# Token mix of a recurrent block: scaled copy on ScalarE and one fused pass on VectorE, in place of a difference and two fused passes

## The edit

Before, VectorE made y - y_prev for each block (once for both mixes, but twice for tile 0) and then, in two fused passes, mu times the difference plus y_prev. After, ScalarE writes mu*y into a ring (two slots, and from tile 1 on two more for xr), and VectorE adds (1-mu)*y_prev in one fused pass per mix; (1-mu) is computed once at the start. ScalarE now waits for the reload of y and for the pass that frees a slot of the ring; VectorE waits for ScalarE's product.

```diff
--- before.py
+++ after.py
@@ -85,7 +85,8 @@
         xbf = [sb("xbf0", [128, NB * N], BF16), sb("xbf1", [128, NB * N], BF16)]
         xra = sb("xra", [128, NB * N], BF16)
         y1a = sb("y1a", [128, NB * (N + 1)], F32)
-        dif = sb("dif", [128, 2 * N], F32)
+        muy = sb("muy", [128, 2 * N], F32)
+        omu = sb("omu", [128, 16], F32)
         zs = sb("zs", [128, 4 * N], BF16)
         zq = sb("zq", [128, NB * N], BF16)
         var = sb("var", [128, N], F32)
@@ -106,6 +107,7 @@
         kab = [sb("kab0", [128, NB * N], BF16), sb("kab1", [128, NB * N], BF16)]
         xrb = sb("xrb", [128, NB * N], BF16)
         rl = sb("rl", [128, 2 * N], F32)
+        muy2 = sb("muy2", [128, 2 * N], F32)
 
         bank = [es.enter_context(nc.psum_tensor(f"b{i}", [128, N], F32)) for i in range(6)]
         psm = es.enter_context(nc.psum_tensor("psm", [128, N], F32))
@@ -126,9 +128,10 @@
         s_msq, s_rs, s_zq = sem("msq"), sem("rs"), sem("zq_done")
         s_rl, s_kab, s_r = sem("rl_done"), sem("kab_done"), sem("r_done")
         s_xs, s_scan, s_var, s_sub, s_app = sem("xs"), sem("scan"), sem("var_done"), sem("sub"), sem("app")
-        s_dif, s_xk, s_xr, s_om = sem("dif_done"), sem("xk_mix"), sem("xr_mix"), sem("om")
+        s_myk, s_myr, s_xk, s_xr, s_om = sem("muy_k"), sem("muy_r"), sem("xk_mix"), sem("xr_mix"), sem("om")
         s_aff, s_car, s_z, s_zs, s_res = sem("aff"), sem("car"), sem("z_add"), sem("zs_done"), sem("res_add")
 
+        s_omu = sem("omu")
         block = es.enter_context(nc.Block())
 
         zx = wkb[:, :].bitcast(F32)
@@ -381,6 +384,26 @@
                     a.wait_ge(s_yo[t % 2][k // 4], 16 * (t // 2))
                 a.activation(out=blk(rb[t % 2], k), in_=bank[gidx % 6][:, :], func=AF.Sigmoid).then_inc(s_r, 1)
 
+            def muy_k(t, k):
+                a.wait_ge(s_y1[k], 16 * (t + 1))
+                if t == 1 and k < 2:
+                    a.wait_ge(s_xr, 8)
+                elif 8 * t + k >= 2:
+                    a.wait_ge(s_xk, 8 * t + k - 1)
+                a.activation(out=ring(muy, k, 2), in_=y1now(t, k), func=AF.Copy,
+                             scale=bpk[:, 32 + k:33 + k]).then_inc(s_myk, 1)
+
+            def muy_r(t, k):
+                a.wait_ge(s_y1[k], 16 * (t + 1))
+                if t == 0 and k < 2:
+                    a.wait_ge(s_xk, 8)
+                elif t == 1 and k < 2:
+                    a.wait_ge(s_scan, NU)
+                else:
+                    a.wait_ge(s_xr, 8 * t + k - 1)
+                a.activation(out=ring(muy2 if t else muy, k, 2), in_=y1now(t, k), func=AF.Copy,
+                             scale=bpk[:, 24 + k:25 + k]).then_inc(s_myr, 1)
+
             for s in range(END):
                 if s in Q_FIRST:
                     square_mean(Q_FIRST[s])
@@ -397,6 +420,13 @@
                             if i == 8:
                                 relu_square(8 * t + 7)
                             gate(8 * t + i - 8)
+                if NU - 15 <= s < NU - 7:
+                    muy_k(0, s - NU + 15)
+                if NU - 7 <= s < NU + 1:
+                    muy_r(0, s - NU + 7)
+                for t, k in MIX_AT.get(s, ()):
+                    muy_k(t, k)
+                    muy_r(t, k)
                 for q, p in SQ_AT.get(s, ()):
                     square(q, p)
                 if s in Q_FIRST:
@@ -406,6 +436,10 @@
         def _(v):
             v.wait_ge(s_bpk, 16)
             v.wait_ge(s_const, 4)
+
+            v.tensor_scalar(out=omu[:, :], in0=bpk[:, 24:40], scalar1=-1.0, scalar2=1.0,
+                            op0=ALU.mult, op1=ALU.add).then_inc(s_omu, 1)
+            v.wait_ge(s_omu, 1)
 
             def product(u):
                 b = 3 * (u % 2)
@@ -441,29 +475,26 @@
                 v.wait_ge(s_sub, 2 * q + h + 1)
                 v.tensor_tensor(out=z3(q, h), in0=z3(q, h), in1=rstd4, op=ALU.mult).then_inc(s_app, 1)
 
-            def difference(t, k, n):
-                v.wait_ge(s_y1[k], 16 * (t + 1))
-                v.tensor_tensor(out=ring(dif, n, 2), in0=y1now(t, k), in1=y1prev(t, k),
-                                op=ALU.subtract).then_inc(s_dif, 1)
-                v.wait_ge(s_dif, n + 1)
-
-            def mix_k(t, k, n):
+            def mix_k(t, k):
+                v.wait_ge(s_myk, 8 * t + k + 1)
                 if t < 2:
                     v.wait_ge(s_trio, 3 * UIDX[((5, 7)[t], NB - 1)] + 3)
                 else:
                     v.wait_ge(s_grp, 24 * (t - 2) + 8)
-                v.scalar_tensor_tensor(out=blk(xk[t % 2], k), in0=ring(dif, n, 2), scalar=bpk[:, 32 + k:33 + k],
-                                       in1=y1prev(t, k), op0=ALU.mult, op1=ALU.add).then_inc(s_xk, 1)
-
-            def mix_r(t, k, n):
+                v.scalar_tensor_tensor(out=blk(xk[t % 2], k), in0=y1prev(t, k), scalar=omu[:, 8 + k:9 + k],
+                                       in1=ring(muy, k, 2), op0=ALU.mult, op1=ALU.add).then_inc(s_xk, 1)
+
+            def mix_r(t, k):
+                v.wait_ge(s_myr, 8 * t + k + 1)
                 if t == 0:
                     v.wait_ge(s_trio, 3 * UIDX[(6, NB - 1)] + 3)
                 elif t == 1:
                     v.wait_ge(s_z, NU)
                 else:
                     v.wait_ge(s_grp, 24 * (t - 2) + 16)
-                v.scalar_tensor_tensor(out=blk(xr[t % 2], k), in0=ring(dif, n, 2), scalar=bpk[:, 24 + k:25 + k],
-                                       in1=y1prev(t, k), op0=ALU.mult, op1=ALU.add).then_inc(s_xr, 1)
+                v.scalar_tensor_tensor(out=blk(xr[t % 2], k), in0=y1prev(t, k), scalar=omu[:, k:k + 1],
+                                       in1=ring(muy2 if t else muy, k, 2), op0=ALU.mult,
+                                       op1=ALU.add).then_inc(s_xr, 1)
 
             def gated(t, k):
                 gidx = 24 * t + 16 + k
@@ -492,18 +523,12 @@
                 if s in Q_FOURTH:
                     scale(Q_FOURTH[s], 1)
                 if NU - 15 <= s < NU - 7:
-                    k = s - NU + 15
-                    difference(0, k, k)
-                    mix_k(0, k, k)
+                    mix_k(0, s - NU + 15)
                 if NU - 7 <= s < NU + 1:
-                    k = s - NU + 7
-                    difference(0, k, 8 + k)
-                    mix_r(0, k, 8 + k)
+                    mix_r(0, s - NU + 7)
                 for t, k in MIX_AT.get(s, ()):
-                    n = 8 * t + 8 + k
-                    difference(t, k, n)
-                    mix_k(t, k, n)
-                    mix_r(t, k, n)
+                    mix_k(t, k)
+                    mix_r(t, k)
 
         @block.tensor
         def _(p):
```

## The computation

```python
# x: (8, 4096, 1024) float32; all weights 1024 x 1024
g, v, d = x @ Wg + bg, x @ Wv + bv, x @ Wd + bd
a = 0.001 + 0.998 * sigmoid(d)
h = linear_scan(a, sigmoid(g) * tanh(v))        # h_t = a_t * h_(t-1) + s_t along the sequence
y = layernorm(x + h)
y_prev = shift(y)                               # one step back, zero at the start
xk = mu_k * y + (1 - mu_k) * y_prev
xr = mu_r * y + (1 - mu_r) * y_prev
out = sigmoid(xr @ W_r.T) * (square(relu(xk @ W_k.T)) @ W_v.T)
result = layernorm(y + out)
```

## The kernel as it stood

| | before |
|---|---|
| time, median of 3 runs | 769.79 us |
| profiled execution, its own time | 769.2 us |
| its span, slowest core (cores 760.7 to 767.6) | 767.6 us |
| TensorE (PE) busy | 710.1 us (93%) |
| VectorE (DVE) busy | 483.4 us (63%) |
| GpSimd (POOL) busy | 370.5 us (48%) |
| ScalarE (ACT) busy | 366.2 us (48%) |
| VectorE busy from 330 to 410 us | 72.2 of 80 us |
| TensorE busy in the same stretch | 76.3 of 80 us |

### One profiled run, no edit

The page is one execution under the profiler, slowest core; times in us unless marked ns, Lnnn a source line. Parts: engine busy times, 40 slices in busy tenths (PEclk is TensorE's granted clock), DMA queues, the critical chain, the costliest instruction groups (busy, mean ns, idle before and its releaser), DMA issues.

```text
span 767.6 us, 11381 instructions; the slowest of 8 cores (760.7 to 767.6 us)
## 1 busy us (share of the span) xinstructions
PE 710.1 (93%) x3199; PEld 320.4 (42%) x3264; DVE 483.4 (63%) x472; ACT 366.2 (48%) x528; POOL 370.5 (48%) x380
## 2 busy tenths in 40 slices
PE   0799999997998999998999999999999999999972
PEld 0344444443443444444444444444444444444420
DVE  0234334729473875798998987777678677764254
ACT  0344446572646464644555262645437163644621
POOL 8145667854484758466560623416060431616070
PEclk9999999998999999999999999999999999999995
DMA  8999328699557984151341501414050231402022
GB/s 144 150 167 159 81 51 135 123 188 201 167 119 165 231 216 162 42 164 42 97 165 56 161 4 70 151 55 166 1 196 25 110 110 56 165 1 111 0 111 109
DMA packets 36876, 88.87 MB, mean 116 GB/s; under 512 B 3536, under 2 KB 3536, under 8 KB 34768
## 3 DMA queue, kind: packets, MB, share of 16 engines
q1 hardware_dynamic: 29328, 67.17, 27.5%
q0 software_dynamic: 7488, 20.97, 18.3%
HBM read 75.55 MB, written 33.55 MB: 142 GB/s over the span
## 4 chain that ended last, share of the span: by engine, by line
PE 77%; DMA 9%; POOL 4%; issue 4%; DVE 3%; ACT 1%; DVEq 1%; POOLq 0%; ACTq 0%; SPq 0%
PE b L545 41%; PE b L521 32%; DMA wdb<-wd 4%; DMA y1d<-z 3%; PE psq L557 3%; DMA y1d<-wkb 2%; PE psm L554 1%; POOL zs L280 1%; POOL z L271 1%; POOL aa L261 1%; DVE z L442 1%; DVEq L76 1%; DVE sg L414 0%; ACT kab L374 0%; DVE z L426 0%
## 5 line engine op out<-in xcount | busy, mean ns | idle before, releaser
L426 DVE TENSOR_TENSOR_SCAN z<-aa,carry,sg 128x512 f32<-128x512 f32 x56 | 80.2, 1433 | 86.5 <-POOL carry L268 52.1
L521 PE MATMUL b<-xbf,wgb 128*128 128x512 bf16 x373 | 91.5, 384 | 24.0 <-DMA wdb<-wd 23.4
L271 POOL TENSOR_TENSOR z<-z,xres 128x512 f32<-128x512 f32 x56 | 104.1, 1858 | 16.1 <-POOL carry L268 11.0
L545 PE MATMUL b<-kab,wob 128*128 128x512 bf16 x503 | 111.3, 379 | 0.5
L521 PE MATMUL b<-xbf,wvb 128*128 128x512 bf16 x377 | 92.0, 385 | 6.7 <-DVE sg L414 6.3
L261 POOL TENSOR_SCALAR aa<-aa 128x512 f32<-128x512 f32 x64 | 44.6, 696 | 105.2 <-ACT aa L336 103.9
L286 POOL TENSOR_TENSOR r<-r,y1a 128x512 f32<-128x512 f32 x32 | 38.4, 1223 | 116.4 <-DVE r L473 116.4
L521 PE MATMUL b<-xbf,wdb 128*128 128x512 bf16 x380 | 91.3, 383 | 0.2
L286 POOL TENSOR_TENSOR r<-r,z 128x512 f32<-128x512 f32 x32 | 37.1, 1179 | 111.8 <-DVE r L473 111.7
L414 DVE TENSOR_TENSOR sg<-sg,b 128x512 f32<-128x512 f32 x64 | 43.6, 681 | 73.7 <-ACT b L333 73.7
L367 ACT ACTIVATE rl<-b 128x512 f32<-128x512 f32 x64 | 38.0, 595 | 89.9 <-PE b L545 84.0
(11 more groups left out here) (62 smaller groups left out, 1053.8 us busy)
## 6 DMA issues: line engine op xcount, KB each, us to landing
xres<-xt SPq DMA_DIRECT2D x64, 256.0 KB, 6.2
yt<-r SPq DMA_DIRECT2D x16, 1024.0 KB, 3.9
y1d<-z SPq DMA_DIRECT2D x14, 1024.0 KB, 6.1
z<-y1d SPq DMA_DIRECT2D x32, 256.5 KB, 5.7
y1a<-y1d SPq DMA_DIRECT2D x24, 256.5 KB, 5.6
xbf<-xt POOLq DMA_DIRECT2D x12, 512.0 KB, 12.3
wgb<-wg POOLq DMA_DIRECT2D x8, 256.0 KB, 34.6
wvb<-wv POOLq DMA_DIRECT2D x8, 256.0 KB, 35.8
```

The lines of the kernel that those rows point to most:

```text
L271: g.tensor_tensor(out=zb, in0=zb, in1=ring(xres, u, 4), op=ALU.add).then_inc(s_z, 1)
L426: v.tensor_tensor_scan(out=zcols(t, k, k + 1), data0=ring(aa, u, 3), data1=ring(sg, u, 3), initial=carry[:, k:k + 1], op0=ALU.mult, op1=AL ...
L521: mm = p.matmul(out=bank[b + gi][:, :], lhsT=wt(w, k, kc), rhs=blk(xin[t % 3], kc), start=(kc == 0), stop=(kc == NB - 1))
L545: mm = p.matmul(out=bank[gidx % 6][:, :], lhsT=wt(w, k, kc), rhs=blk(rhs, kc), start=(kc == 0), stop=(kc == NB - 1))
```

## Forecast, written ahead of the run

TensorE, 93% busy, was taken to bound the kernel. 769.8 us plus 3 at the change of stage plus 2 over six later tiles, less about 1 for the earlier scan, was given as 773.5 us, range 767.5 to 779.

## Measured

About level: a run takes 0.41% more time than it did.

The kernel after takes 772.28 us against 768.52 us before (medians); the ratio is 1.0041, 95% interval 1.0024 to 1.0057, so the change costs 3.2 us (1.8 to 4.4).

A forecast was written before the change was run, and what follows sets the result against it.

The forecast's parts named there:

- The stop of about 3 us at the change of stage: Change of stage: the last square, at 400.3 us before, ends near 404, and TensorE stands about 3 us longer.
- The last scan: Change of stage: VectorE's last scan, for which ScalarE waited 4.87 us, comes about 3.5 us earlier when VectorE is relieved.
- the seven products: ScalarE, from the first relu to the last square at the change of stage: seven mu products added, 4.0 us.
- the waits among them: ScalarE, from the first relu to the last square: waits of some 3 us for the ring and the reload.
- The stalls of later tiles, 2 us in the sum: Later tiles: products and a wait use up the squares' margin, costing 0 to 1 us per tile, some 2 over six.
- the margin: A later tile: squares ended at 490.7 us, TensorE began on them at 493.4; six products, 3.4 us, and waiting use that up.
- 1 us of waiting: A later tile: ScalarE waits 1 us beside its six products of 3.4 us.
- The relief of VectorE, 1 us in the sum: Change of stage: the earlier last scan, with VectorE relieved, takes about 1 us off the sum.
- The price of a product: ScalarE: each of 128 added activations of 128x512 costs about 0.55 to 0.6 us, some 75 us in all.

## Looking back

### Why the prediction was right, and where its sum was not

The forecast was 773.5 us, 3.7 us more than before, most of it from a longer stop of TensorE at the change of stage. The measured 3.2 us (1.8 to 4.4) come from there, but of the terms of the sum one did not come, one was missing, and the total is close in part by luck.

**The main cause.** At the change of stage TensorE waits for the last squares of the first stage's last tile before it goes on with the second stage. The change puts seven mu products (mu times y) into ScalarE's list ahead of the last of them, and TensorE's wait grows from 0.45 to 4.04 us. From the first matmul of the second stage to the first of its tile 1 TensorE takes 49.9 us on most cores, 45.8 before. With this one square moved ahead of the seven products, and nothing else, the stretch shrinks to 44.0 us and the kernel takes 0.9970 of the time of before (0.9947 to 0.9994). With six copies of the same size in that place of the kernel before, and nothing else changed, it takes 1.0063 of before (1.0039 to 1.0086). ScalarE's 75 us of added work are not what costs: they are there in full in the first of these runs. ScalarE takes its list in order, square behind product, as the timeline shows in each kernel; the Trainium skill says the same of its queue ("ACT/DVE are strict FIFO", TensorE: Matmul & The Clock Gate, in "Architectural detail: the array is 16× 32×32, not 1× 128×128").

**The stop of about 3 us at the change of stage: right in kind and about right in size.** The forecast had the last square end near 404 us, where before it ended at 401.35, and TensorE stand about 3 us longer. It ended at 404.0 on the core shown; counted from the first matmul of the second stage it and TensorE's next matmul come 2.4 us later, on every core. The parts were less exact. The last scan came 3.2 us sooner (3.5 in the forecast), the seven products started 0.61 us apart, 4.3 us (4.0), and the waits among them were 1.2 us for VectorE to free the ring and nothing for the reload (some 3). The forecast's own parts add up to an end near 404.9, not 404.

**The clock: not in the sum.** Behind the stop of 4.04 us the granted clock fell from 1.00 to 0.50, and the matmuls ran at 1.2 GHz for some 3 us. From the first matmul behind the wait to tile 1 TensorE took 1.3 to 1.7 us more than before on seven cores and 2.8 on one. With the late 2.4 us that makes the 4.1 by which the stretch grew on most cores. With the square moved ahead of four of the seven products the wait was 1.60 us, the clock stayed at 1.00, the stretch was the 45.8 us of before, and this term was nothing. The Trainium skill has the rule (TensorE: Matmul & The Clock Gate, "What's actually happening"): the slow level is the default and activity releases it. The trace agrees: 0.50 behind the stop, and 0.96 on the core shown from 2.8 us later on, when TensorE worked without a pause.

**The stalls of later tiles, 2 us in the sum: none came.** This is the step that failed. From the first matmul of tile 1 to the last of tile 7 both kernels take 308.4 us on every core. The products did delay the squares there: the last one ends 16.5 us after the start of its tile, before 13.7. But the margin was larger than the forecast took it. It set the end of the last square against the first square sum, 2.7 us; the matmuls that read the last square are the last two of eight, 1.3 us later, so the margin was 4.0 us and the delay 2.9. And it counted 1 us of waiting, which was nothing: ScalarE came to its first product 6.5 us after the start of tile 2, and y had landed after 5.0 us. Before, it had landed after 7.1 us, so on the old times the product would have waited 0.6 us, an estimate from these figures; but the relief of VectorE let the reload start 1.7 us sooner. The forecast took the reload where it stood before.

**The relief of VectorE, 1 us in the sum: 1.2 us, in another place.** The forecast looked for it in a pause of TensorE at the change of stage, 0.99 us for a pair sum. That pause went away, but TensorE then waits for the late square anyway, so it only waits there the longer: the wait grew by 3.6 us for 2.4 us of lost time. Taken off beside a stop that was worked out from the end of that square, the 1 us was counted twice. What did come is one tile earlier, at the end of the first stage: TensorE's wait for a pair sum falls there from 1.9 to 0.3 us and the stretch from 46.1 to 44.9 us.

**The price of a product: low.** Taken as 0.55 to 0.6 us after a relu of the same size, it measured 0.72 us, with starts 0.61 us apart in a row; 128 of them were put at 75 us, which is what ScalarE's busy time grew by. An estimate by the Trainium skill's formula for an activation with one pointer operand (ScalarE: Activation LUTs, "What ACT_TABLE_LOAD costs") is 186 + 93 + 0.833 x 512 = 706 ns, less 93 of overlap 613. The trace agrees with both, 0.72 and 0.61 us.

The measured terms together: 2.4 us of late square and 1.7 of clock, less 1.2, are 2.9 us against 3.2 measured. The forecast's terms, 3 + 2 - 1, make 773.8 us, written as 773.5. It was luck that they came as close: a stall of 2 us that did not come stood in for a clock that fell by about as much.

### What to carry to other kernels

Work moved to an engine that is half idle cost by its place in that engine's list here, not by its amount: look for the item behind it that the bottleneck engine waits for, and put that item first. One square ahead of seven products turns a change that loses 0.4% into one that gains 0.3%. When you compare such a margin, set the last producer against the last reader, not against the first of the group, and ask what the relieved engine lets start sooner: here it was the reload, by 1.7 us.

### What the runs showed of the hardware

- A stop of TensorE can cost more than its length. With a wait of 4.04 us the granted clock fell to 0.50 on all eight cores, 0.4 us before the end of the wait on the one shown and about 1.3 us behind it on another, and the matmuls behind the wait lost 1.3 to 1.7 us on seven cores and 2.8 on one; with a wait of 4.13 us in the padded kernel before they lost 1.6 to 2.9 us; with one of 1.60 us the clock stayed at 1.00 and nothing was lost.
- A scaled copy of 128x512 float32 from SBUF to SBUF with a per-channel scale took 0.72 us on ScalarE, a relu of the same size from PSUM 0.59 us. The copies brought no loads of activation tables: 32 before and 32 after.
